# B turned on TensorE instead of multiplied anew, high parts first, and a last tile normalised by VectorE, in a two-layer network on eight cores

## What was changed

- B with channels on partitions is no longer multiplied (six matmuls for each half); two transposes of `bn` for each half write it (`bturn`), and ScalarE copies that out. C's four column tiles are now two fills of two.
- In half 0, k, v and q begin with the products of the high parts, before the low parts of weight and x are waited for.
- x (turned) lands in rows of 2 KB instead of 1 KB for each partition.
- The sum for the exactness test gives one value instead of 128 equal ones.
- In the last layernorm VectorE adds the epsilon; for the last of the four tiles it also normalises, where ScalarE did so before with a bias that GpSimd prepared.
- Warm-up matmuls: 5 instead of 8 before k, 6 new ones before q, 12 instead of 23 before `down0` of half 1, none instead of 3 before the last `down1`.
- Orders: `z` ahead of the join; VectorE does `pairs` 1 before `y` 0; ScalarE does all four silus before the first square and `bturn` 1 before the last C; GpSimd adds the bias (`x2` 1) before the scales of the third layernorm.

```diff
@@ -101,19 +101,20 @@
     "pe": [
-        ("warm", "k0", 8), ("k", 0), ("v", 0), ("q", 0), ("out", 0), ("k", 1), ("v", 1), ("q", 1), ("tr", 0),
-        ("out", 1), ("up0", 0, 0), ("up0", 0, 1), ("up0", 0, 2), ("up0", 0, 3), ("up0", 0, 4), ("restsum", 0),
-        ("up0", 0, 5), ("tr", 1), ("branch", 0), ("down0", 0), ("up0", 1, 0), ("up0", 1, 1), ("up0", 1, 2),
-        ("up0", 1, 3), ("up0", 1, 4), ("up0", 1, 5), ("hs", 0), ("warm", "down0_1", 23), ("down0", 1), ("small", 0),
-        ("bc", 0, 0), ("bc", 0, 1), ("bc", 0, 2), ("join", 0), ("z", 0, 0), ("hs", 1), ("spread", 0), ("xturn", 0),
-        ("z", 0, 1), ("decays", 0), ("small", 1), ("z", 1, 0), ("pairs", 0), ("spread", 1), ("bc", 1, 0),
-        ("xturn", 1), ("ds", 0), ("z", 1, 1), ("pairs", 1), ("bc", 1, 1), ("y", 0), ("ds", 1), ("bc", 1, 2),
-        ("decays", 1), ("fc1", 0), ("spread", 2), ("y", 1), ("pairs", 2), ("fc1", 1), ("fc1", 2), ("spread", 3),
-        ("fc1", 3), ("fc1", 4), ("ds", 2), ("y", 2), ("pairs", 3), ("fc1", 5), ("fc1", 6), ("fc1", 7), ("wout", 0),
-        ("y", 3), ("squares", 0), ("fc2", 0), ("fc2", 1), ("squares", 1), ("tq", 0), ("wout", 1), ("restsum", 1),
-        ("up1", 0, 0), ("up1", 0, 1), ("branch", 1), ("up1", 0, 2), ("up1", 0, 3), ("tq", 1), ("warm", "up1_0_4", 3),
-        ("up1", 0, 4), ("up1", 0, 5), ("up1", 1, 0), ("up1", 1, 1), ("up1", 1, 2), ("down1", 0), ("up1", 1, 3),
-        ("down1", 1), ("up1", 1, 4), ("up1", 1, 5), ("down1", 2), ("warm", "down1_3", 3), ("down1", 3), ("join", 1),
+        ("warm", "k0", 5), ("k", 0), ("v", 0), ("warm", "q0", 6), ("q", 0), ("out", 0), ("k", 1), ("v", 1), ("q", 1),
+        ("tr", 0), ("out", 1), ("up0", 0, 0), ("up0", 0, 1), ("up0", 0, 2), ("up0", 0, 3), ("up0", 0, 4),
+        ("restsum", 0), ("up0", 0, 5), ("tr", 1), ("branch", 0), ("down0", 0), ("up0", 1, 0), ("up0", 1, 1),
+        ("up0", 1, 2), ("up0", 1, 3), ("up0", 1, 4), ("up0", 1, 5), ("hs", 0), ("warm", "down0_1", 12), ("down0", 1),
+        ("small", 0), ("bc", 0, 0), ("bc", 0, 1), ("bturn", 0), ("z", 0, 0), ("join", 0), ("hs", 1), ("spread", 0),
+        ("xturn", 0), ("z", 0, 1), ("decays", 0), ("small", 1), ("z", 1, 0), ("pairs", 0), ("spread", 1),
+        ("bc", 1, 0), ("xturn", 1), ("ds", 0), ("z", 1, 1), ("pairs", 1), ("bc", 1, 1), ("y", 0), ("ds", 1),
+        ("bturn", 1), ("decays", 1), ("fc1", 0), ("spread", 2), ("y", 1), ("pairs", 2), ("fc1", 1), ("fc1", 2),
+        ("spread", 3), ("fc1", 3), ("fc1", 4), ("ds", 2), ("y", 2), ("pairs", 3), ("fc1", 5), ("fc1", 6), ("fc1", 7),
+        ("wout", 0), ("y", 3), ("squares", 0), ("fc2", 0), ("fc2", 1), ("squares", 1), ("tq", 0), ("wout", 1),
+        ("restsum", 1), ("up1", 0, 0), ("up1", 0, 1), ("branch", 1), ("up1", 0, 2), ("up1", 0, 3), ("tq", 1),
+        ("warm", "up1_0_4", 3), ("up1", 0, 4), ("up1", 0, 5), ("up1", 1, 0), ("up1", 1, 1), ("up1", 1, 2),
+        ("down1", 0), ("up1", 1, 3), ("down1", 1), ("up1", 1, 4), ("up1", 1, 5), ("down1", 2), ("down1", 3),
+        ("join", 1),
     ],
...
@@ -123,16 +124,16 @@
         ("up0", 1, 5), ("hi", "fc1"), ("small", 0), ("dte", 0), ("bc", 0, 0), ("dt", 0), ("hat", 1), ("step", 0),
-        ("bc", 0, 1), ("hs", 1), ("bc", 0, 2), ("xturn", 0), ("z", 0, 0), ("small", 1), ("decays", 0), ("dte", 1),
-        ("z", 0, 1), ("dt", 1), ("z", 1, 0), ("xturn", 1), ("z", 1, 1), ("bc", 1, 0), ("bc", 1, 1), ("step", 1),
-        ("decays", 1), ("silu", 0), ("silu", 1), ("bc", 1, 2), ("silu", 2), ("square", 0), ("silu", 3), ("fc1", 0),
+        ("bc", 0, 1), ("hs", 1), ("bturn", 0), ("xturn", 0), ("z", 0, 0), ("small", 1), ("decays", 0), ("dte", 1),
+        ("z", 0, 1), ("dt", 1), ("z", 1, 0), ("xturn", 1), ("z", 1, 1), ("bc", 1, 0), ("bturn", 1), ("bc", 1, 1),
+        ("step", 1), ("decays", 1), ("silu", 0), ("silu", 1), ("silu", 2), ("silu", 3), ("square", 0), ("fc1", 0),
         ("fc1", 1), ("wout",), ("x2", 0), ("fc1", 2), ("square", 1), ("hi", "up1"), ("fc1", 3), ("fc1", 4),
...
         ("up1", 1, 2), ("uph1", 1, 2), ("up1", 1, 3), ("uph1", 1, 3), ("uph1", 1, 4), ("up1", 1, 4), ("up1", 1, 5),
-        ("uph1", 1, 5), ("last", 0), ("last", 1), ("last", 2), ("last", 3),
+        ("uph1", 1, 5), ("last", 0), ("last", 1), ("last", 2),
     ],
...
@@ -144,7 +145,7 @@
         ("hsl", 1), ("spread", 0), ("lo", "fc1", 2), ("small", 1), ("lo", "fc1", 3), ("dtr", 1), ("pairs", 0),
-        ("spread", 1), ("dt", 1), ("state", 0), ("y", 0), ("pairs", 1), ("state", 1), ("spread", 2), ("pairs", 2),
+        ("spread", 1), ("dt", 1), ("state", 0), ("pairs", 1), ("y", 0), ("state", 1), ("spread", 2), ("pairs", 2),
         ("y", 1), ("fc1", 0), ("spread", 3), ("fc1", 1), ("y", 2), ("fc1", 2), ("fc1", 3), ("pairs", 3), ("state", 2),
...
@@ -152,17 +153,17 @@
         ("sum1", 1), ("stats", "ffn1", 1), ("up1", 1, 4), ("up1", 1, 5), ("sum1", 2), ("stats", "ffn1", 2),
-        ("sum1", 3), ("stats", "ffn1", 3),
+        ("sum1", 3), ("stats", "ffn1", 3), ("last", 3),
     ],
...
         ("twice", 1), ("gate", 0), ("xw", 2), ("xdt", 3), ("fold", 0), ("cf", 2), ("gate", 1), ("dx", 2), ("dx", 3),
-        ("x2", 0), ("cf", 3), ("fold", 1), ("gate", 2), ("fold", 2), ("gate", 3), ("rms", 0), ("fold", 3),
-        ("sumy", 0), ("x2", 1), ("rms", 1), ("sumy", 1), ("uph1", 0, 1), ("uph1", 0, 2), ("uph1", 0, 3),
-        ("uph1", 0, 4), ("uph1", 0, 5), ("uph1", 1, 1), ("uph1", 1, 2), ("uph1", 1, 3), ("sum1", 0), ("uph1", 1, 4),
-        ("uph1", 1, 5), ("sum1", 1), ("sum1", 2), ("sum1", 3),
+        ("x2", 0), ("cf", 3), ("fold", 1), ("gate", 2), ("fold", 2), ("gate", 3), ("rms", 0), ("fold", 3), ("x2", 1),
+        ("sumy", 0), ("rms", 1), ("sumy", 1), ("uph1", 0, 1), ("uph1", 0, 2), ("uph1", 0, 3), ("uph1", 0, 4),
+        ("uph1", 0, 5), ("uph1", 1, 1), ("uph1", 1, 2), ("uph1", 1, 3), ("sum1", 0), ("uph1", 1, 4), ("uph1", 1, 5),
+        ("sum1", 1), ("sum1", 2), ("sum1", 3),
     ],
...
@@ -255,7 +256,7 @@
         T = KD * S
-        xt = place(0, [KD, S])
+        xt = place(0, [NHALF, KD, HT])
         xh, xl = place(T, [KD, S], F16), place(T + T // 2, [KD, S], F16)
...
@@ -384,7 +387,7 @@
             def load_xt(h):
-                sp.dma_start(xt[:, :, tokens(h)], ins["xt"][h].rearrange("p (k s) -> p k s", k=KD)).then_inc(
+                sp.dma_start(flat(xt[:, h]), ins["xt"][h]).then_inc(
                     xt_in[h], 16)
...
@@ -411,7 +414,10 @@
             for i in range(NT):
-                sp.wait_ge(yout_done, i + 1)
+                if i < NT - 1:
+                    sp.wait_ge(yout_done, i + 1)
+                else:
+                    sp.wait_ge(final_done, 1)
                 sp.dma_start(out[tile_tokens(i)], yout[:, i, :]).then_inc(stored, 16)
...
@@ -509,8 +515,28 @@
 
+            def first_half(which):
+
+                w, dst = f"w{which}", fill(f"{which}0")
+                pe.wait_ge(xh_done, 1)
+                pe.wait_ge(hi_done, HIGHS.index(w) + 1)
+                for part, weights, x in ((0, hi[w], xh), (1, lo[w], xh), (2, hi[w], xl)):
+                    if part == 1:
+                        pe.wait_ge(lo_done[w], 1)
+                    if part == 2:
+                        pe.wait_ge(xl_done, 1)
+                    for m in range(KD):
+                        for k in range(KD):
+                            last = mm(dst[:, m * HT:(m + 1) * HT], weights[:, k, m * P:(m + 1) * P], x[:, k, tokens(0)],
+                                      start=part == 0 and m == 0 and k == 0, stop=part == 2 and k == KD - 1,
+                                      skip_group_check=True)
+                ready(last, f"{which}0")
+
             def qkv(which):
                 def go(h):
+                    if h == 0:
+                        first_half(which)
+                        return
                     name = f"{which}{h}"
...
@@ -576,7 +602,7 @@
             def b_and_c(h, j):
-                columns = ([DXB] + [NSMALL + i * P for i in range(GH)])[2 * j:2 * j + 2]
+                columns = [NSMALL + i * P for i in range(2 * j, 2 * j + 2)]
                 dst = fill(f"bc{h}_{j}")
...
@@ -608,7 +634,8 @@
                     dst = fill(name)
-                    pe.wait_ge(bc_done, 3 * (c // TPH + 1))
+                    pe.wait_ge(bc_done, 2 * (c // TPH + 1))
+                    pe.wait_ge(bt_done, c // TPH + 1)
                     part = slice(g * HD, (g + 1) * HD)
...
@@ -667,6 +694,13 @@
 
+            def b_turn(h):
+                dst = fill(f"bturn{h}")
+                pe.wait_ge(xbn_done, TPH * (h + 1))
+                for j, i in enumerate(tiles(h)):
+                    last = nc.tensor.transpose(dst[:, j * P:(j + 1) * P], bn[:, i, :], ident[:])
+                ready(last, f"bturn{h}")
+
             def gate(h, q):
...
@@ -700,12 +734,12 @@
                 for n in range(len(EXACT[f])):
-                    last = mm(dst[:, 0:1], allone[:], rest[:, at + n:at + n + 1], start=n == 0,
+                    last = mm(dst[0:1, 0:1], allone[:, 0:1], rest[:, at + n:at + n + 1], start=n == 0,
```

(54 more changed lines are left out.)

## The program it belongs to

```python
x = L0_attn_x                                    # (8, 512, 256)
# 1: linear attention
q, k, v = x @ Wq.T, x @ Wk.T, x @ Wv.T
x = layernorm(x + (q * cumsum(k * v, axis=-2) * denom) @ Wo.T)
# 2: feed-forward with integer weights, 704 wide
W = (wq - 128) * scale[:, None]
x = layernorm(x + (silu(x @ Wg.T) * (x @ Wu.T)) @ Wd.T)
# 3: mamba2 beside an MLP, on hs = layernorm(x)
z, xb, Bp, Cp, dt = split(hs @ W_in)             # 512, 128, 128, 512, 8
state = state * dA_t + (dt_t * x_t) B_t ; y_t = C_t . state      # per head
attn = rmsnorm(y * silu(z)) @ W_out
mlp = gelu(hs @ fc1 + b1) @ fc2 + b2
x = layernorm(x + attn + mlp + x)
# 4: feed-forward with ternary weights, 704 wide
x = layernorm(x + (silu(x @ g.T * gs) * (x @ u.T * us)) @ d.T * ds)
```

## The kernel as it stood

| what | value |
| --- | --- |
| three runs, us | 154.13, 135.47, 154.53 |
| profiled execution, us | 135.17 |
| span of the slowest core, us | 133.5 (cores 132.4 to 133.5) |
| mean granted TensorE clock | 0.986 to 0.997 of full speed |
| TensorE matmul busy | 120.4 us, 90% |
| VectorE busy | 104.6 us, 78% |
| ScalarE busy | 92.4 us, 69% |
| GpSimd busy | 68.2 us, 51% |
| DMA | 11.67 MB; GB/s in the first six slices of 3.3 us: 95, 209, 316, 293, 316, 324 |
| chain that ended last | TensorE 53%, VectorE 15%, ScalarE 15%, issue 6%, DMA 5%, GpSimd 4% |

### Profiler output for the unedited kernel

One profiled execution on the slowest core, in us unless ns is written; L12 is line 12 of the kernel. 1 busy time (PEld: TensorE's weight loads), 2 busy tenths in 40 slices (PEclk: granted clock), 3 DMA queues, 4 the chain that ended last, 5 costly groups with the idle time before them and its releaser, 6 DMA issues.

```text
span 133.5 us, 2755 instructions; the slowest of 8 cores (132.4 to 133.5 us)
## 1 busy us (share of the span) xinstructions
PE 120.4 (90%) x981; PEld 95.2 (71%) x981; DVE 104.6 (78%) x218; ACT 92.4 (69%) x170; POOL 68.2 (51%) x114
## 2 busy tenths in 40 slices
PE   6966897999999999999999999999999899999620
PEld 4645775898879888967678356478988788888310
DVE  1256879958888999999999999899878535679860
ACT  3363089799999968771439999974976635975431
POOL 8500030057058240596379979972674515376851
PEclk9999999999999999999999999999999999999998
DMA  3999999995000000007840000000000000000112
GB/s 95 209 316 293 316 324 298 211 341 206 7 0 2 0 5 5 7 0 219 258 196 0 0 5 2 0 0 0 5 0 0 0 0 5 0 2 0 39 44 84
DMA packets 3984, 11.67 MB, mean 87 GB/s; under 512 B 512, under 2 KB 2048, under 8 KB 3584
## 3 DMA queue, kind: packets, MB, share of 16 engines
q1 hardware_dynamic: 3968, 11.44, 28.2%
HBM read 10.92 MB, written 0.52 MB: 86 GB/s over the span
## 4 chain that ended last, share of the span: by engine, by line
PE 53%; DVE 15%; ACT 15%; issue 6%; DMA 5%; POOL 4%; SPq 1%; POOLq 0%; DVEq 0%
PE bank L439 30%; PE bank L490 7%; DMA stage_b<-in_wv 5%; PE bank L613 3%; PE bank L633 3%; PE bank L604 3%; ACT sg L799 3%; PE bank L628 2%; DVE early L990 2%; ACT hat L830 2%; ACT hh L815 2%; ACT xa L830 2%; DVE ffn_w L969 2%; PE bank L498 1%; ACT fc_hi L743 1%
## 5 line engine op out<-in xcount | busy, mean ns | idle before, releaser
L1275 POOL TENSOR_TENSOR hl<-h,hh 128x256 f16<-128x256 f32 x20 | 14.6, 740 | 6.1 <-ACT hh L815 6.0
L1050 DVE SCALAR_TENSOR_TENSOR h<-bank,cols,sg 128x256 f32<-128x256 f32 (+1 forms) x24 | 11.4, 481 | 5.4 <-ACT sg L799 4.0
L439 PE MATMUL bank<-th,ffn_w 128*128 128x256 f16 x66 | 12.4, 272 | 0.0
L799 ACT ACTIVATE sg<-bank,cols 128x256 f32<-128x256 f32 x20 | 9.0, 471 | 4.5 <-PE bank L439 4.3
L1257 POOL TENSOR_SCALAR ve_attn<-mv_attn 128x2 f32<-128x2 f32 x2 | 0.5, 230 | 21.1 <-DVE mv_attn L1009 21.1
L439 PE MATMUL bank<-tl,ffn_w 128*128 128x256 f16 x44 | 10.8, 273 | 0.0
L439 PE MATMUL bank<-fc_hi,ffn_w 128*128 128x256 f16 x64 | 10.6, 272 | 0.0
L439 PE MATMUL bank<-tl,up_hi 128*128 128x256 f16 x44 | 10.3, 272 | 0.0
L439 PE MATMUL bank<-th,up_hi 128*128 128x256 f16 x44 | 10.3, 273 | 0.0
L1138 DVE TENSOR_TENSOR_SCAN decay<-bank,entries 128x512 f32<-128x512 f32 x8 | 9.6, 1205 | 0.0
L439 PE MATMUL bank<-early,attn_w 128*128 128x256 f16 x72 | 8.4, 273 | 1.2 <-DVE early L961 0.7
(11 more groups left out here) (218 smaller groups left out, 392.7 us busy)
## 6 DMA issues: line engine op xcount, KB each, us to landing
stage_c<-in_dn SPq DMA_DIRECT2D x2, 768.0 KB, 11.7
stage_a<-in_up SPq DMA_DIRECT2D x1, 1408.0 KB, 8.9
stage_b<-in_fc SPq DMA_DIRECT2D x1, 1024.0 KB, 19.7
stage_a<-in_fc SPq DMA_DIRECT2D x1, 1024.0 KB, 8.6
stage_a<-in_up0b SPq DMA_DIRECT2D x1, 896.0 KB, 11.2
decay<-in_wssm SPq DMA_DIRECT2D x1, 776.0 KB, 15.1
early<-in_xt SPq DMA_DIRECT2D x2, 256.0 KB, 5.5
stage_a<-in_up0a SPq DMA_DIRECT2D x1, 512.0 KB, 6.9
```

The costliest lines, as they stand in the source:

```text
L439: op = mm(dst, left, right, start=first and n == 0, stop=last and n == len(pairs) - 1, skip_group_check=True)
L799: nc.scalar.activation(sg[:, q % 3, :], src[:, 0:HT], ACT.Silu, scale=scale[:, 2 * p:2 * p + 1]).then_inc(f["sg"], 1)
L1050: v.scalar_tensor_tensor(out=h32[p0:P, q % 3, :], in0=src[p0:P, c0:c0 + HT], scalar=scale[p0:P, t:t + 1], in1=sg[p0:P, q % 3, :], op0=ALU. ...
L1275: g.tensor_tensor(hl[:, p, tokens(h)], h32[:, q % 3, :], hh[:, p, tokens(h)], ALU.subtract).then_inc(f["hl"], 1)
```

## Measured

The edit saved 0.76% of the run time.

| | before | after |
| --- | --- | --- |
| median of 13 runs, us | 153.95 | 150.19 |
| lowest of 13 runs, us | 134.97 | 133.89 |
| ratio after to before, of the runs named below | | 0.9924, 95% interval 0.9892 to 0.9955 |
| profiled execution, us | 135.17 | 134.0 |
| spans of the cores, us | 132.4 to 133.5 | 131.2 to 132.3 |

Some executions fall into the longer state that belongs to the chip (eight of 13 before, nine after, and every run of the kernel before beside the first four experiments), so the ratio compares 133.89 to 134.65 us with 134.97 to 135.47 us, and those four experiments carry no ratio.

A forecast was written before the change was run, and what follows sets the result against it. Prediction: loading, splitting wv and v's matmuls bound the start, TensorE 51.6 to 99 us, a VectorE, GpSimd and ScalarE relay the end. Savings 0.76 + 0.55 + 0.1 + 0.4 = 1.8 of 135.5 gave 133.7 us, range 131.5 to 135.3.

The forecast's parts named there:

- B by transposes: Middle, half 1: two transposes replace B's six matmuls of 0.76 us on the chain, saving 0.55 us; half 0 nothing.
- High parts first: Start, half 0: a third of v's twelve matmuls runs before the low part of wv, saving 0.46 us.
- x in rows of 2 KB: Start: the longer rows may bring wv earlier, a guess of 0.3 us.
- The exactness sum: Middle: the sum for the exactness test saves some 0.1 us.
- The end: Last aggregate to last output tile: 1.48 us left of 2.04, another tile's add first; about 0.4 us saved.
- The other side: Second block's last product: fewer warm-ups halve the granted clock, about 138.5 us; chance of over 2% slower 0.07.

The follow-up runs named there:

- the first four experiments: The changed kernel with one thing altered each: old end, last store on ScalarE's queue, old half 0 order, old GpSimd order; mean spans 131.67, 131.55, 131.80, 131.70 us.

## Looking back

### Why the prediction was wrong in its number, and where its sum held

The forecast was 133.7 us, between 131.5 and 135.3, a saving of 1.8 us. The median of all 13 runs was 150.19 us, far outside that range. The forecast started from the lowest time before, 135.5 us, and did not say that its range was for such runs only; no term of the sum has to do with that. The four runs that the ratio compares took 133.89 to 134.65 us.

By these the kernel became faster by 0.76% (ratio 0.9924, 0.9892 to 0.9955), about 1.0 us and not 1.8. The main causes of the gain are two pieces of work taken off the chain. B by transposes gave 0.63 us: with B multiplied again, the stretch from 50 to 103 us went from 52.77 to 53.40 us, and the mean span of the cores that kept their clock from 131.76 to 132.32 us. The start of half 0 on the high parts gave 0.51 us in its stretch: with that order and the warm-ups beside it put back, the stretch from ScalarE's start on wv to the first matmul by wo went from 5.43 to 5.94 us. The main cause of the shortfall is the end: its compute became 0.36 us shorter, and the tail behind it 0.47 us longer (means of eight cores). The rest of the shortfall of 0.8 us is 0.3 us for an earlier wv and 0.1 us for the exactness sum, neither of which came, less some 0.1 us that the first two gave above their forecast.

**High parts first** was forecast at 0.46 us and passed on by the serial stages. It measured 0.51 us. On the cores without a late load the stretch behind it kept its length, 37.6 us. That all of it reaches the end is not shown. The load of the weights for the second block's last product was waited for on some cores (0.53 us at 21 us on one), and in five kernels with the new order the stretch behind was 37.85 us in the mean of 40 cores, against 37.67 us before. With the old order put back, the mean span was 131.80 us, only 0.04 us above the changed kernel's, with an error of 0.09 us.

**x in rows of 2 KB** was a guess of 0.3 us for an earlier wv, drawn from low DMA rates in the first slices. This step failed: with rows of 1 KB put back, ScalarE's start on wv did not move later (6.79 against 7.09 us). x itself came 1.0 us later (5.4 against 4.4 us at the median; 0.3 to 0.7 us of it if five other kernels with rows of 2 KB are the measure). On most cores k was ready early and waited, and v hung on wv; on two of eight the late x held up the start by 0.1 and 0.3 us. Whether the rows are worth something by that way stays open: the ratio to the kernel before was the same 0.9924, the mean span 0.25 us longer, with an error of 0.09 us.

**B by transposes** was forecast at 0.55 us in half 1 and nothing in half 0. Nothing in half 0 held: TensorE's wait in front of the second `hs` transposes grew from 0.34 to 0.77 us (idle of the weight loads). In half 1 the price of two transposes was set too low, 0.21 us where 0.37 was measured. The row that was halved, 0.42 us for four, is that of their weight loads; the transposes themselves took 0.66 us for four in the kernel before, and half of that, 0.33 us, would have been close. The saving in TensorE's work was 0.76 - 0.37 = 0.39 us. That the stage gave 0.63 us, near the forecast, is luck, for what made it so was not foreseen. TensorE's chain reached the third layernorm 0.39 us earlier while ScalarE and VectorE, at their own pace there, wrote the low parts of the weight dn1 as before. GpSimd's product of two columns, which makes the bias of the norm, had been 0.61 us long: it began when the second of VectorE's two pieces had just begun and lasted to its end. Now it began inside the first piece and took 0.37 us. With B multiplied again it took 0.61 us again. With GpSimd's order alone put back it stayed at 0.37 us, so the new order is not the reason. In every core trace at full clock, of all the kernels, it ended 0.05 to 0.06 us behind the end of a piece. The Trainium skill, GPSIMD Engine Reference, section Specifications, says that GpSimd's SBUF interfaces are shared with VectorE and contend with VectorE instructions that have two SBUF inputs. The trace agrees: the pieces of dn1 have two such inputs, and the product ended at 103.79 us where the piece ended at 103.73 us.

**The exactness sum** was forecast at 0.1 us. The chain shows its four matmuls at 0.17 instead of 0.34 us, but the gain does not reach the end. In the changed kernel, VectorE's first products of the last block start 6.37 us behind the `tq` transposes instead of 6.46 us. The third one starts at 9.17 us in both kernels, since the work there waits for ScalarE's pass over the second half of the third layernorm, which starts at 7.68 us in both.

**The end** was forecast at 0.4 us: VectorE normalises the last tile without the two small GpSimd products and ScalarE's longer pass. The compute gave 26.32 - 25.96 = 0.36 us, but by two errors that cancel. From the last aggregate to the last tile it took 1.28 us, not the 1.48 of the forecast, as the power took 0.57 us and not 0.71. But VectorE's additions of the epsilon, of which one was priced at 0.15 us, push the last aggregate back: it ends 24.68 us behind the `tq` transposes, 24.20 us with the end of before put back and 24.30 us in the kernel before. The difference of the latter two, 0.1 us, is no gain of the exactness sum, which is gone by then; it is there without the three warm-ups before the last product, which were forecast to give nothing, though they were not tested alone. With the end of before it was lost again: a small GpSimd instruction ran beside a VectorE addition, took 0.45 instead of 0.22 us, and the last tile was written at 26.42 us, 0.1 us later than before.

The step that failed is the silent one behind the end, that the store follows at a fixed distance. From the last tile to the end of the span it took 2.35 us before and 2.82 us after (means of eight cores), and 2.29 us with the old end put back in the changed kernel. In the old end the last two stores are issued 1.40 us apart, in the new one 0.92 us. With the last store on ScalarE's queue, at the same 0.92 us, the tail was 2.45 us. So most of the 0.5 us is the price of standing closely behind another store in one queue. The Trainium skill, DMA: Bandwidth & Descriptors, section Issuing engines are not separate DMA queues, says that starting transfers from several engines saves only the time on the sequencer. The trace agrees in the mean: with the other queue the last store's issue fell from 0.67 to 0.37 us, and its landing behind the issue stayed at 1.7 us. On single cores it looks different: the issue took 0.47 to 1.25 us on five cores of the changed kernel, with 1.4 us to the landing behind it, and 0.33 us on the other three, with 2.1 to 2.3 us. What stalls inside the queue stays open.

The sum by the means of eight cores: the first matmul by wo is 0.62 us earlier (13.11 to 12.49 us, high parts first and the luck of the loads), the `tq` transposes 1.3 us, the last tile 1.7 us, the end of the span 1.2 us. The last step goes the wrong way, by 0.47 us.

**The other side**, a lower granted clock in the gaps of fewer warm-ups, did not come: from 40 to 50 us, where the last product of the second block lies, the granted clock was full on all cores before and after, although TensorE's busy time in these 10 us fell from 10.0 to between 8.9 and 9.4 us. The warm-ups cut there filled waits only, as forecast.

### What to carry to other kernels

When the last output is made earlier, look also at the store before it: the span ends when the last transfer lands, and a saving that brings two stores closer together in one queue can be lost whole. Price each step of a change by a stretch between two fixed points on all cores, since a stretch without late loads repeats to 0.02 us where the whole time varies by 0.5 us and more; then hold the sum of the stretches against the mean span of all cores, which can show that a step is not passed on. Take the length of an instruction from its own row and not from that of its weight loads. When a term comes out right, check its parts: two of the terms here were right by errors that cancel.

### What the runs showed of the hardware

- A GpSimd product of 128x2 elements took 0.19 us at the first layernorm and 0.37 or 0.61 us beside VectorE's pieces with two SBUF inputs, where it ended 0.05 to 0.06 us behind the end of a piece. An instruction of 128x1 elements took 0.45 instead of 0.22 us beside a VectorE addition of two SBUF inputs.
- A store of 128 KB issued 0.92 us after another on the same queue ended on average 2.82 us after its tile was written, 2.29 us at a distance of 1.40 us, and 2.45 us at 0.92 us on another queue (means of eight cores of one execution each).
- The load of one weight of 256 KB can come late on one core alone: ScalarE waited 3.11 us for wq on one core of eight, which set the time of the whole kernel.
